# A graph network's adjacency ring: ten places of one pair of chunks in place of five places of a quad

## The chip, the cores and the metric

The kernel runs on the 8 cores of one Trainium2 chip. Each core computes 512 of the 4096 output rows, with no traffic between the cores. The metric is the time of one execution on the device in microseconds, of the slowest core.

## What is computed

Two message-passing layers over one 4096 x 4096 adjacency matrix, all in float32, each with a layer norm and a relu ahead of it and a residual around it:

```python
h = relu(layernorm(x))                                   # x: 4096 x 128
inv_deg = 1 / (sum(adj, axis=1) + beta)
x = x + inv_deg[:, None] * (adj @ h + beta[:, None] * h) @ kernel + bias
h = relu(layernorm(x))
messages = h @ W_msg + b_msg
logits = (messages @ W_q) @ (messages @ W_k).T / sqrt(128) + gate_bias
gates = sigmoid(logits) * adj * adj
updated = relu(concat([h, gates @ messages]) @ W_upd + b_upd)
x = x + layernorm(updated) * ln_gamma + ln_beta
```

The first layer needs `adj @ h` and the row sums for all 4096 rows, since every row's message enters the second; of the second layer a core computes its own 512 rows. So each core reads the whole matrix once (64 MB), and its own block of rows a second time for the gates (8 MB).

## The kernel before

The first layer goes through 8 blocks of 512 rows (`b`), the core's own first. In a block the 4096 columns are 32 chunks of 128, two chunks are a unit (`k` from 0 to 15), and two units are a quad. The host has laid the matrix out transposed and by quad, so that one load brings 128 partitions of 8 KB each, 1 MB.

**The ring.** `adj` holds RING = 5 quads. SP issues every load of a quad (line 357), in order. From the sixth on it first waits in `tile_done` (line 352 and its neighbours) until both units of the quad five places back are done with: until their native product or their low part is through, and VectorE has summed them into the degrees. Each place has one semaphore. The consumers wait in `landed` (line 301), all for the quad, whichever of its units they need; VectorE waits at the first unit of a quad alone. SP issues the loads of x and of the weights between the quads, too. A queue works in order: while SP waits for one place, no later load is issued, though its place may be free.

**A unit** goes one of two ways. A native unit (all of block 0, eight of block 1, units 14 and 15 of every later block) is multiplied in float32 straight from the ring (line 405). A split unit is rounded by ScalarE to `tile_hi` (`adj_hi`, line 629), the rest is taken by GpSimd (`adj_lo`, line 1018) or, for two or three units of a block, VectorE (`part_lo`, line 840) to `tile_lo`, and TensorE makes three faster products of it (lines 388, 389, 392). The rounded tiles are in a ring of their own of five. VectorE adds every unit to the degree sums in PSUM (`add_degrees`, lines 826 and 829), each addition behind the last.

**The epilogue** of a block (projection, residual, layer norm, relu, turn, message) runs in the next block, in steps at places that tables of unit numbers set: `PE_TURN = 9` is the transpose of h2 on TensorE (line 446), which waits for ScalarE's relu, `ACT_RELU = 11` (line 661). Every engine works through its own program in order; ScalarE splits unit 11 ahead of that relu. The gates of the own rows (6 of the 8 groups) run beside blocks 2 to 7: ScalarE issues their loads on its own queue (line 606, half a quad each, into `gate_adj`), and TensorE adds them up at line 496, at units 11 and 14. The last two groups come through the ring after the last block.

Of the kernel before, what the change touches and what calls it, by code (L numbers as in the profile page):

```python
# [27 lines left out]
QUADS = CHUNKS // QUAD  # L28
PAIR = 2
UNITS = CHUNKS // PAIR  # L30
RING = 5
TILE_RING = 5
LN_EPS = 1e-5

# [11 lines left out]
GROUP_START = [g * QUAD for g in range(GROUPS)]  # L46
GROUP_SIZE = [QUAD] * GROUPS

X_AFTER_QUAD = {0: (1, 2), 1: (3,), 2: (4,), 3: (5,), 4: (6,), 5: (7,)}
FIRST_WEIGHT_AFTER_QUAD = 7  # L50
WEIGHTS_AFTER_QUAD = 9
ROWS_AFTER_QUAD = 14


GATED_FROM = 2
# [32 lines left out]
def native(b, k):  # L88
    return k in NATIVE.get(b, ())
# [26 lines left out]
def gnn_kernel(nc, x, adj_t, weights, rows, cols, out):  # L116
    ctx = ExitStack()
    with ctx:
        def sb(name, shape, dt=F32):
            return ctx.enter_context(nc.sbuf_tensor(name, shape, dt))  # L120
# [5 lines left out]
            return ctx.enter_context(nc.semaphore(name))  # L126


        adj = sb("adj", [P, RING, QUAD, W])
        gate_adj = sb("gate_adj", [P, QUAD, W])  # L130
        tile_hi = sb("tile_hi", [P, TILE_RING, PAIR, W], F32R)
        tile_lo = sb("tile_lo", [P, TILE_RING, PAIR, W], F32R)
# [127 lines left out]
        def by_chunk(ap):  # L260
            return ap.rearrange("p (a f) -> p a f", a=QUAD)

        def adj_unit(b, k):
            return adj[:, (b * QUADS + k // 2) % RING, k % 2 * PAIR:(k % 2 + 1) * PAIR, :]

        def gate_tile(x):

            if x < IN_STREAM:
                return gate_adj[:, :, :]
            return adj[:, (BLOCKS * QUADS + x - IN_STREAM) % RING, :, :]  # L270

        def gate_pair(x, pr):
            return gate_tile(x)[:, pr * PAIR:(pr + 1) * PAIR, :]

        def logits_of(m):

# [22 lines left out]
        def landed(eng, d):  # L299

            eng.wait_ge(adj_landed[d % RING], 16 * (d // RING + 1))

        def gate_pair_landed(eng, x, pr):
            if x < IN_STREAM:
                eng.wait_ge(gate_adj_landed[pr], 16 * (x + 1))
            else:
                landed(eng, BLOCKS * QUADS + x - IN_STREAM)

        def adj_ready(eng, b, k):

            landed(eng, b * QUADS + k // 2)

        def wait_lo(eng, unit):
            if unit in LO_POOL:
                eng.wait_ge(lo_pool_ready, LO_POOL.index(unit) + 1)
            else:
                eng.wait_ge(lo_vector_ready, LO_VECTOR.index(unit) + 1)
# [24 lines left out]
        @block.sync  # L342
        def _(sp):
            def tile_done(d):

                b, q = d // QUADS, d % QUADS
                for k in (2 * q, 2 * q + 1):
                    if native(b, k):
                        sp.wait_ge(native_used, NATIVES.index((b, k)) + 1)
                    else:  # L350
                        wait_lo(sp, (b, k))
                sp.wait_ge(deg_added, b * DEG_OPS + 2 * q + 1)

            def load(d, b, q):
                if d >= RING:
                    tile_done(d - RING)
                sp.dma_start(adj[:, d % RING, :, :], adj_t[b, q]).then_inc(adj_landed[d % RING], 16)

            def load_x(g):
                sp.dma_start(group_cols(x1, g), group_cols(x, g)).then_inc(x_landed[g], 16)  # L360

            load_x(0)
            for d in range(BLOCKS * QUADS):
                load(d, d // QUADS, d % QUADS)
                for g in X_AFTER_QUAD.get(d, ()):
                    load_x(g)
                if d == FIRST_WEIGHT_AFTER_QUAD:
                    sp.dma_start(BIAS0, rows[0:F].partition_broadcast(P)).then_inc(bias_landed, 16)
                    sp.dma_start(W0, weights[:, 0, :]).then_inc(w0_landed, 16)
                if d == WEIGHTS_AFTER_QUAD:  # L370
                    sp.dma_start(w_sb[:, 1:6, :], weights[:, 1:6, :]).then_inc(w_landed, 16)
                if d == ROWS_AFTER_QUAD:
                    sp.dma_start(rows_sb[:, F:4 * F + 1], rows[F:4 * F + 1].partition_broadcast(P)).then_inc(
                        rows_landed, 16)
            for x_tail in range(IN_STREAM, BLOCKS):
                load(BLOCKS * QUADS + x_tail - IN_STREAM, 0, x_tail)
            for half in range(2):
                sp.wait_ge(out_ready, half + 1)
                sp.dma_start(half_cols(out, half), half_nodes(node_a, 0, half).rearrange("p a f -> p (a f)")).then_inc(
                    out_stored, 16)  # L380
            sp.wait_ge(out_stored, 32)
# [416 lines left out]
        def _(dve):  # L798
# [17 lines left out]
            def add_degrees(b, k):  # L816

                if k == 0:
                    return
                if k == 1 or k % 2 == 0:  # L820
                    adj_ready(dve, b, k)
                here = adj_unit(b, k)
                if k == 1:
                    if b:
                        dve.wait_ge(deg_done, b)
                    dve.tensor_tensor(deg_ps[:, :, :], adj_unit(b, 0), here, ALU.add).then_inc(deg_added, 1)
                    return
                dve.wait_ge(deg_added, b * DEG_OPS + k - 1)
                dve.tensor_tensor(deg_ps[:, :, :], deg_ps[:, :, :], here, ALU.add).then_inc(deg_added, 1)  # L829
# [252 lines left out]
```

## Time and profile before

| | |
|---|---|
| median of 3 runs | 318.55 us (317.52 to 318.66) |
| the profiled execution: its time | 318.75 us |
| its span, on the slowest core (6) | 316.9 us |
| spans of the eight cores | 311.5 to 316.9 us |
| TensorE busy | 290.2 us (92%) |
| VectorE / GpSimd / ScalarE busy | 249.8 / 243.1 / 194.6 us |
| read from memory by a core | 78.27 MB, 248 GB/s over the span |
| issues of a quad | 66, of 1024 KB each, median 10.9 us to landing |

Busy time is the time in which an engine had an instruction in work; TensorE's is modelled, and a TensorE that is busy may still run below its peak. The chain of waits follows the work back from the last instruction to what released it, and again from there. In it and in the waits, a name such as "ACT tile_hi L629" is an engine (PE is TensorE, DVE VectorE, ACT ScalarE, POOL GpSimd, SP the engine that issues most loads), the tile that it writes and the line. A q behind an engine's name is its sequencer, which waits and issues; "issue" is time in which the engine waited for nothing that the profile shows.

### The profile page before, as it was taken

What the parts mean: (1) busy time and instruction counts of PE and PEld (TensorE: products, weight loads), DVE (VectorE), ACT (ScalarE), POOL (GpSimd) and SP (SyncE); (2) the same over time, 40 slices, a digit from 0 to 9 for tenths busy, and PEclk for the clock granted to TensorE, in tenths of its full rate; (3) what the DMA queues carried; (4) which work ended last, traced back from release to release, by engine and by line L of the source; (5) the groups of instructions that cost most, each with busy time, mean ns of one, the idle gap of its engine ahead of it and who ended that gap; (6) DMA issues with size and microseconds to landing.
All of it is one profiled execution on the core that took longest, in us unless ns stands there. A gap on an engine that the chain in (4) does not pass through costs nothing.

```text
span 316.9 us, 3725 instructions; the slowest of 8 cores (311.5 to 316.9 us)
## 1 busy us (share of the span) xinstructions
PE 290.2 (92%) x1185; PEld 200.6 (63%) x1185; DVE 249.8 (79%) x373; ACT 194.6 (61%) x288; POOL 243.1 (77%) x166
## 2 busy tenths in 40 slices
PE   7699889769997899999998999999999999999991
PEld 6343345537685657886686658765786668866551
DVE  1486964897989986998878986999699877994734
ACT  4355531563869564796449755896479645974631
POOL 2565860797899999997999979997999999960302
PEclk9979999979999999999999999999999999999997
DMA  7999999878599746999399929997599929950000
GB/s 166 265 394 228 343 299 352 291 265 278 190 333 382 255 157 181 300 351 363 66 274 345 388 122 228 331 349 289 161 304 369 344 75 292 337 241 0 2 0 33
DMA packets 13411, 78.76 MB, mean 249 GB/s; under 512 B 1616, under 2 KB 2256, under 8 KB 4944
## 3 DMA queue, kind: packets, MB, share of 16 engines
q1 hardware_dynamic: 11520, 72.23, 67.5%
q10 hardware_dynamic: 1872, 6.31, 7.1%
q8 instruction: 9, 0.15, 0.2%
q14 instruction: 10, 0.08, 0.1%
HBM read 78.27 MB, written 0.26 MB: 248 GB/s over the span
## 4 chain that ended last, share of the span: by engine, by line
PE 50%; DMA 17%; POOL 17%; DVE 7%; ACT 3%; SPq 2%; issue 2%; POOLq 0%; DVEq 0%; ACTq 0%
POOL tile_lo L1018 13%; DMA adj<-in_adj_t 10%; PE agg_ps L392 8%; PE gate_agg_ps L496 8%; PE agg_ps L388 7%; PE agg_ps L389 7%; DMA x<-in_x 7%; PE agg_ps L405 6%; DVE deg_ps L829 3%; ACT tile_hi L629 2%; DVE tile_lo L840 2%; PE scr L451 2%; PE logit_ps L388 2%; PE logit_ps L392 1%; PE logit_ps L389 1%
## 5 line engine op out<-in xcount | busy, mean ns | idle before, releaser
L1018 POOL TENSOR_TENSOR tile_lo<-adj,tile_hi 128x1024 fp32r<-128x1024 f32 x72 | 186.4, 2618 | 23.5 <-ACT tile_hi L629 23.3
L829 DVE TENSOR_TENSOR deg_ps<-deg_ps,adj 128x1024 f32<-128x1024 f32 x112 | 137.4, 1227 | 10.5 <-DMA adj<-in_adj_t 6.0
L629 ACT ACTIVATE tile_hi<-adj 128x1024 fp32r<-128x1024 f32 x92 | 95.5, 1054 | 43.4 <-DMA adj<-in_adj_t 22.9
L392 PE MATMUL agg_ps<-tile_lo,h_hi 128*128 128x512 f32 x184 | 73.4, 399 | 8.9 <-POOL tile_lo L1018 8.9
L388 PE MATMUL agg_ps<-tile_hi,h_hi 128*128 128x512 f32 x184 | 77.1, 419 | 0.7 <-ACT tile_hi L629 0.7
L405 PE MATMUL agg_ps<-adj,msg 128*128 128x512 f32 x144 | 67.7, 613 | 5.2 <-DMA adj<-in_adj_t 5.2
L389 PE MATMUL agg_ps<-tile_hi,h_lo 128*128 128x512 f32 x184 | 72.0, 391 | 0.0
L405 PEld LDWEIGHTS agg_ps<-adj,msg 128*128 128x128 f32 x144 | 27.4, 197 | 36.6 <-issue 28.3
L392 PEld LDWEIGHTS agg_ps<-tile_lo,h_hi 128*128 128x128 f32 x184 | 34.7, 189 | 19.9 <-POOL tile_lo L1018 12.8
L840 DVE TENSOR_TENSOR tile_lo<-adj,tile_hi 128x1024 fp32r<-128x1024 f32 x20 | 40.1, 2005 | 2.2 <-ACT tile_hi L629 2.1
L388 PEld LDWEIGHTS agg_ps<-tile_hi,h_hi 128*128 128x128 f32 x184 | 34.8, 189 | 9.6 <-issue 3.7
L389 PEld LDWEIGHTS agg_ps<-tile_hi,h_lo 128*128 128x128 f32 x184 | 34.8, 189 | 8.7 <-issue 2.2
L991 POOL TENSOR_SCALAR ve_sb<-mean_var_sb 128x4 f32<-128x4 f32 (+1 forms) x11 | 6.3, 569 | 28.4 <-DVE mean_var_sb L809 27.9
L615 ACT ACTIVATE msg<-x,agg_sb 128x128 f32<-128x128 f32 x32 | 13.2, 482 | 17.5 <-POOL agg_sb L1001 17.5
L496 PE MATMUL gate_agg_ps<-gate_adj,msg 128*128 128x512 f32 x48 | 22.6, 592 | 0.0
L704 ACT ACTIVATE logit_ps<-logit_ps,rows_sb 128x1024 f32<-128x1024 f32 x14 | 15.0, 1068 | 5.9 <-PE logit_ps L392 5.9
L805 DVE BATCH_NORM_STATS2 agg_sb<-x 128x6 f32<-128x128 f32 x32 | 7.0, 281 | 13.7 <-DMA x<-in_x 13.7
L496 PEld LDWEIGHTS gate_agg_ps<-gate_adj,msg 128*128 128x128 f32 x48 | 9.1, 190 | 11.1 <-issue 10.8
L845 DVE TENSOR_TENSOR inv_deg<-agg_ps,cols_sb 128x4 f32<-128x4 f32 x8 | 1.3, 159 | 18.5 <-PE scr L439 14.2
L991 POOL TENSOR_SCALAR agg_sb<-agg_sb 128x4 f32<-128x4 f32 x8 | 2.8, 345 | 15.4 <-DVE agg_sb L809 15.4
L892 DVE TENSOR_TENSOR gate_adj<-gate_adj,logit_ps 128x1024 f32<-128x1024 f32 x12 | 14.5, 1210 | 0.0
L654 ACT ACTIVATE agg_sb<-agg_ps 128x512 f32<-128x512 f32 x7 | 4.2, 600 | 14.6 <-PE agg_ps L405 14.6
(114 smaller groups left out, 350.3 us busy)
## 6 DMA issues: line engine op xcount, KB each, us to landing
adj<-in_adj_t SPq DMA_DIRECT2D x66, 1024.0 KB, 10.9
gate_adj<-in_adj_t ACTq DMA_DIRECT2D x12, 512.0 KB, 10.2
x<-in_x SPq DMA_DIRECT2D x8, 256.0 KB, 14.0
w_sb<-in_weights SPq DMA_DIRECT2D x1, 320.0 KB, 16.1
out<-node_a SPq DMA_DIRECT2D x2, 128.0 KB, 1.7
rows_sb<-in_rows SPq DMA_DIRECT2D x1, 192.5 KB, 12.5
rows_sb<-in_rows SPq DMA_DIRECT2D x1, 64.0 KB, 16.6
w_sb<-in_weights SPq DMA_DIRECT2D x1, 64.0 KB, 15.5
```

Source lines behind the costliest of these rows:

```text
L388: pe.matmul(dst, w_hi, m_hi, start=start, stop=False)
L389: pe.matmul(dst, w_lo, m_hi, start=False, stop=False)
L392: return pe.matmul(dst, w_hi, m_lo, start=False, stop=stop)
L405: mm = pe.matmul(dst, msg[:, c, :], adj_unit(b, k)[:, i, :], start=start, stop=stop)
L496: mm = pe.matmul(gate_agg_ps[:, :], msg[:, c, :], gate_pair(x, pr)[:, i, :], start=c == 0, stop=c == CHUNKS - 1)
L615: i = act.activation(msg[:, c, :], x1[:, c, :], ACT.Relu, bias=shift[:, n:n + 1], scale=rstd[:, n:n + 1])
L629: act.activation(tile_hi[:, tile_slot(unit), :, :], adj_unit(b, k), ACT.Copy).then_inc(hi_ready, 1)
L704: act.activation(logits_of(m)[:, :, :], logits_of(m)[:, :, :], ACT.Sigmoid, bias=GATE_BIAS, scale=float(F) ** -0.5).then_inc(sig_ready, 1)
L829: dve.tensor_tensor(deg_ps[:, :, :], deg_ps[:, :, :], here, ALU.add).then_inc(deg_added, 1)
L840: dve.tensor_tensor(tile_lo[:, s, :, :], adj_unit(b, k), tile_hi[:, s, :, :].bitcast(F32), ALU.subtract).then_inc(lo_vector_ready, 1)
L892: dve.tensor_tensor(gate_pair(x, pr), gate_pair(x, pr), logits_of(m)[:, :, :], ALU.mult).then_inc(gate_ready, 1)
L1018: pool.tensor_tensor(tile_lo[:, s, :, :], adj_unit(b, k), tile_hi[:, s, :, :].bitcast(F32), ALU.subtract).then_inc(lo_pool_ready, 1)
```

## The change

RING becomes 10 and a place one pair of chunks, a unit; the ring's bytes stay. Each unit is loaded by a DMA of its own, 128 partitions of 4 KB at a stride of 8 KB, has its own semaphore, and is handed back by itself: SP waits for that unit's product or low part and its degree sum. The order of the bytes stays, and x and the weights keep their places in it (the tables now count units). TensorE, ScalarE and GpSimd run the same instructions in the same order. VectorE waits for a landing at every unit.

```diff
--- before.py
+++ after.py
@@ -28,7 +28,7 @@
 QUADS = CHUNKS // QUAD
 PAIR = 2
 UNITS = CHUNKS // PAIR
-RING = 5
+RING = 10
 TILE_RING = 5
 LN_EPS = 1e-5
 
@@ -46,10 +46,10 @@
 GROUP_START = [g * QUAD for g in range(GROUPS)]
 GROUP_SIZE = [QUAD] * GROUPS
 
-X_AFTER_QUAD = {0: (1, 2), 1: (3,), 2: (4,), 3: (5,), 4: (6,), 5: (7,)}
-FIRST_WEIGHT_AFTER_QUAD = 7
-WEIGHTS_AFTER_QUAD = 9
-ROWS_AFTER_QUAD = 14
+X_AFTER = {1: (1, 2), 3: (3,), 5: (4,), 7: (5,), 9: (6,), 11: (7,)}
+FIRST_WEIGHT_AFTER = 15
+WEIGHTS_AFTER = 19
+ROWS_AFTER = 29
 
 
 GATED_FROM = 2
@@ -126,7 +126,7 @@
             return ctx.enter_context(nc.semaphore(name))
 
 
-        adj = sb("adj", [P, RING, QUAD, W])
+        adj = sb("adj", [P, RING, PAIR, W])
         gate_adj = sb("gate_adj", [P, QUAD, W])
         tile_hi = sb("tile_hi", [P, TILE_RING, PAIR, W], F32R)
         tile_lo = sb("tile_lo", [P, TILE_RING, PAIR, W], F32R)
@@ -260,17 +260,22 @@
         def by_chunk(ap):
             return ap.rearrange("p (a f) -> p a f", a=QUAD)
 
+        def load_of(b, k):
+
+            return b * UNITS + k
+
         def adj_unit(b, k):
-            return adj[:, (b * QUADS + k // 2) % RING, k % 2 * PAIR:(k % 2 + 1) * PAIR, :]
-
-        def gate_tile(x):
+            return adj[:, load_of(b, k) % RING, :, :]
+
+        def tail_load(x, pr):
+
+            return BLOCKS * UNITS + PAIR * (x - IN_STREAM) + pr
+
+        def gate_pair(x, pr):
 
             if x < IN_STREAM:
-                return gate_adj[:, :, :]
-            return adj[:, (BLOCKS * QUADS + x - IN_STREAM) % RING, :, :]
-
-        def gate_pair(x, pr):
-            return gate_tile(x)[:, pr * PAIR:(pr + 1) * PAIR, :]
+                return gate_adj[:, pr * PAIR:(pr + 1) * PAIR, :]
+            return adj[:, tail_load(x, pr) % RING, :, :]
 
         def logits_of(m):
 
@@ -304,11 +309,11 @@
             if x < IN_STREAM:
                 eng.wait_ge(gate_adj_landed[pr], 16 * (x + 1))
             else:
-                landed(eng, BLOCKS * QUADS + x - IN_STREAM)
+                landed(eng, tail_load(x, pr))
 
         def adj_ready(eng, b, k):
 
-            landed(eng, b * QUADS + k // 2)
+            landed(eng, load_of(b, k))
 
         def wait_lo(eng, unit):
             if unit in LO_POOL:
@@ -343,37 +348,38 @@
         def _(sp):
             def tile_done(d):
 
-                b, q = d // QUADS, d % QUADS
-                for k in (2 * q, 2 * q + 1):
-                    if native(b, k):
-                        sp.wait_ge(native_used, NATIVES.index((b, k)) + 1)
-                    else:
-                        wait_lo(sp, (b, k))
-                sp.wait_ge(deg_added, b * DEG_OPS + 2 * q + 1)
-
-            def load(d, b, q):
+                b, k = d // UNITS, d % UNITS
+                if native(b, k):
+                    sp.wait_ge(native_used, NATIVES.index((b, k)) + 1)
+                else:
+                    wait_lo(sp, (b, k))
+                sp.wait_ge(deg_added, b * DEG_OPS + max(k, 1))
+
+            def load(d, b, k):
                 if d >= RING:
                     tile_done(d - RING)
-                sp.dma_start(adj[:, d % RING, :, :], adj_t[b, q]).then_inc(adj_landed[d % RING], 16)
+                sp.dma_start(adj[:, d % RING, :, :],
+                             adj_t[b, k // 2][:, k % 2 * PAIR:(k % 2 + 1) * PAIR, :]).then_inc(adj_landed[d % RING], 16)
 
             def load_x(g):
                 sp.dma_start(group_cols(x1, g), group_cols(x, g)).then_inc(x_landed[g], 16)
 
             load_x(0)
-            for d in range(BLOCKS * QUADS):
-                load(d, d // QUADS, d % QUADS)
-                for g in X_AFTER_QUAD.get(d, ()):
+            for d in range(BLOCKS * UNITS):
+                load(d, d // UNITS, d % UNITS)
+                for g in X_AFTER.get(d, ()):
                     load_x(g)
-                if d == FIRST_WEIGHT_AFTER_QUAD:
+                if d == FIRST_WEIGHT_AFTER:
                     sp.dma_start(BIAS0, rows[0:F].partition_broadcast(P)).then_inc(bias_landed, 16)
                     sp.dma_start(W0, weights[:, 0, :]).then_inc(w0_landed, 16)
-                if d == WEIGHTS_AFTER_QUAD:
+                if d == WEIGHTS_AFTER:
                     sp.dma_start(w_sb[:, 1:6, :], weights[:, 1:6, :]).then_inc(w_landed, 16)
-                if d == ROWS_AFTER_QUAD:
+                if d == ROWS_AFTER:
                     sp.dma_start(rows_sb[:, F:4 * F + 1], rows[F:4 * F + 1].partition_broadcast(P)).then_inc(
                         rows_landed, 16)
             for x_tail in range(IN_STREAM, BLOCKS):
-                load(BLOCKS * QUADS + x_tail - IN_STREAM, 0, x_tail)
+                for pr in range(2):
+                    load(tail_load(x_tail, pr), 0, 2 * x_tail + pr)
             for half in range(2):
                 sp.wait_ge(out_ready, half + 1)
                 sp.dma_start(half_cols(out, half), half_nodes(node_a, 0, half).rearrange("p a f -> p (a f)")).then_inc(
@@ -817,8 +823,9 @@
 
                 if k == 0:
                     return
-                if k == 1 or k % 2 == 0:
-                    adj_ready(dve, b, k)
+                if k == 1:
+                    adj_ready(dve, b, 0)
+                adj_ready(dve, b, k)
                 here = adj_unit(b, k)
                 if k == 1:
                     if b:
```

**SP, at the start of the program.** `x` are the groups of the features, `adj` the ring's loads, `native_used` the units that TensorE has multiplied from the ring. Before:

```order
L360 DMA x<-in_x 128x512
L357 DMA adj<-in_adj_t 128x2048
L360 DMA x<-in_x 128x512 x2
L357 DMA adj<-in_adj_t 128x2048
L360 DMA x<-in_x 128x512
L357 DMA adj<-in_adj_t 128x2048
```

and now:

```order
L365 DMA x<-in_x 128x512
L361 DMA adj<-in_adj_t 128x1024 x2
L365 DMA x<-in_x 128x512 x2
L361 DMA adj<-in_adj_t 128x1024 x2
L365 DMA x<-in_x 128x512
L361 DMA adj<-in_adj_t 128x1024 x2
```

Where one load of 128 x 2048 stood, two of 128 x 1024 stand; nothing has changed places.

**SP, around the end of block 3.** Each row is a load and what it waits for of the place that it fills. Before:

```order
L357 DMA adj<-in_adj_t 128x2048 [waits deg_added,lo_pool_ready]
L357 DMA adj<-in_adj_t 128x2048 [waits deg_added,native_used]
L357 DMA adj<-in_adj_t 128x2048 [waits deg_added,lo_pool_ready]
L357 DMA adj<-in_adj_t 128x2048 [waits deg_added,lo_vector_ready,lo_pool_ready]
L357 DMA adj<-in_adj_t 128x2048 [waits deg_added,lo_pool_ready]
```

and now:

```order
L361 DMA adj<-in_adj_t 128x1024 [waits deg_added,lo_pool_ready] x2
L361 DMA adj<-in_adj_t 128x1024 [waits deg_added,native_used] x2
L361 DMA adj<-in_adj_t 128x1024 [waits deg_added,lo_pool_ready] x3
L361 DMA adj<-in_adj_t 128x1024 [waits deg_added,lo_vector_ready]
L361 DMA adj<-in_adj_t 128x1024 [waits deg_added,lo_pool_ready] x3
```

The load that waited for both native units at the end of a block is two loads, the first of which waits for unit 14 alone.

**VectorE, at the turn from block 0 to block 1.** `adj_landed` has the ring's place behind it. Before:

```order
L829 TENSOR_TENSOR deg_ps<-deg_ps,adj 128x1024 [waits deg_added,adj_landed2]
L829 TENSOR_TENSOR deg_ps<-deg_ps,adj 128x1024 [waits deg_added]
L834 TENSOR_TENSOR deg_sb<-deg_ps,deg_sb 128x512 [waits deg_copied]
L826 TENSOR_TENSOR deg_ps<-adj 128x1024 [waits deg_done,adj_landed3]
L829 TENSOR_TENSOR deg_ps<-deg_ps,adj 128x1024 [waits deg_added,adj_landed4]
L829 TENSOR_TENSOR deg_ps<-deg_ps,adj 128x1024 [waits deg_added]
```

and now:

```order
L836 TENSOR_TENSOR deg_ps<-deg_ps,adj 128x1024 [waits deg_added,adj_landed4]
L836 TENSOR_TENSOR deg_ps<-deg_ps,adj 128x1024 [waits deg_added,adj_landed5]
L841 TENSOR_TENSOR deg_sb<-deg_ps,deg_sb 128x512 [waits deg_copied]
L833 TENSOR_TENSOR deg_ps<-adj 128x1024 [waits deg_done,adj_landed7,adj_landed6]
L836 TENSOR_TENSOR deg_ps<-deg_ps,adj 128x1024 [waits deg_added,adj_landed8]
L836 TENSOR_TENSOR deg_ps<-deg_ps,adj 128x1024 [waits deg_added,adj_landed9]
```

The addition of an odd unit waits for its own landing besides the addition before it; the order is the same.

## Rows read from the trace of the kernel before

**Rows 1.** The page's head: the span, and the engines' busy time.
```profile
span 316.9 us, 3725 instructions; the slowest of 8 cores (311.5 to 316.9 us)
...
PE 290.2 (92%) x1185; PEld 200.6 (63%) x1185; DVE 249.8 (79%) x373; ACT 194.6 (61%) x288; POOL 243.1 (77%) x166
```

**Rows 2.** Stretches of core 6; last three numbers: PE clock, DMA share, GB/s.
```profile
8.00:54.00 46.00, 40.08 (x112) 19.17 (x112) 30.80 (x75) 18.66 (x44) 24.83 (x38) 0.96 0.99 312
148.00:154.00 6.00, 6.00 (x20) 3.16 (x19) 5.87 (x6) 3.31 (x4) 4.98 (x2) 1.00 0.34 143
154.00:164.00 10.00, 10.00 (x57) 8.54 (x56) 6.99 (x19) 4.73 (x5) 9.92 (x6) 1.00 0.81 178
```

**Rows 3.** Chain of waits from 37.8 to 67 us: start us, us, what.
```profile
37.80 16.25 DMA adj<-in_adj_t
54.07 2.01 ACT tile_hi L629 x2
56.11 2.54 DVE tile_lo L840
...
66.82 0.79 PE agg_ps L392
```

**Rows 4.** Waits of PE from 155 to 260 us: total us, times, longest.
```profile
PE agg_ps L446 <- ACT node_a L661: 1.5, 2, 1.0
PE agg_ps L392 <- POOL tile_lo L1018: 1.1, 3, 0.6
```

**Rows 5.** Timeline of PE, then the chain, around the end of block 3.
```profile
149.04 1.88 PE L405 MATMUL agg_ps<-adj,msg 128*128 128x512 f32 x4
...
152.48 1.88 PE L405 MATMUL agg_ps<-adj,msg 128*128 128x512 f32 x4
...
154.43 0.33 SPq L357
...
154.86 15.17 DMA adj<-in_adj_t
```

**Rows 6.** Timeline of ScalarE in block 4: the splits of two quads.
```profile
164.39 1.06 ACT L629 ACTIVATE tile_hi<-adj 128x1024 fp32r<-128x1024 f32 x1 [2.06 <-DMA adj<-in_adj_t]
...
170.05 2.01 ACT L629 ACTIVATE tile_hi<-adj 128x1024 fp32r<-128x1024 f32 x2 [0.53 <-DMA adj<-in_adj_t]
```

**Rows 7.** DMA queues of core 6, then core 7; the loads issued by 38 us.
```profile
q1 hardware_dynamic: 11520, 72.23, 67.5%
q10 hardware_dynamic: 1872, 6.31, 7.1%
...
q1 hardware_dynamic: 11520, 72.23, 70.9%
q10 hardware_dynamic: 1872, 6.31, 5.5%
...
adj<-in_adj_t SPq DMA_DIRECT2D x11, 1024.0 KB, 15.6
```

**Rows 8.** SP's issues in the start; all quad loads from issue to landing.
```profile
2.57 0.94 SPq L357 DMA_DIRECT2D adj<-in_adj_t  x1
...
DMA to landing us min/median/max: 5.8/10.9/20.1
```

**Rows 9.** Chain on VectorE in block 5; its wait-only instructions.
```profile
210.86 0.03 issue
210.88 0.02 DVEq L828
210.91 0.04 issue
210.95 1.24 DVE deg_ps L829
212.19 0.02 issue
...
L828 DVEq EVENT_SEMAPHORE  x56: 21/21/21, 17.2 to 281.7; - x56
```

## The prediction

> **What bounds the kernel now.** I read the spans first, then the chain of waits in order of time, then the stretches, and the waits of single engines last. The profiled execution took 318.75 us against a span of 316.9 us on core 6, the slowest [rows 1], so 1.85 us lie around it. The median of the runs is 318.55 us, 0.2 us below that execution; the sum is made against 318.75.
>
> There are two regimes. The first is the start. The DMA engines are 0.99 busy from 8 to 54 us [rows 2], and the work follows them: the 11th quad is issued at 37.80 us and lands 16.25 us later, ScalarE splits its two units one after the other (2.01 us for both), VectorE takes the second one's low part at 56.11, then the epilogue of block 0 runs over VectorE and GpSimd, and TensorE resumes at 66.82 us [rows 3]. The reader is to see that every step there hands on to another engine, so that a shift of this landing shifts all that follows. The second regime is the rest, in which TensorE is nearly always busy: between 155 and 260 us it waits 2.6 us in all [rows 4]. Of that, 1.5 us are the turn of h2, which waits for ScalarE's relu.
>
> Those 1.5 us come from the ring. At the end of block 3 its two native units are multiplied from 149.04 and from 152.48 us on, 1.88 us each, with a gate aggregate between them. The quad that takes their place is issued only when both are done, at 154.43; the next one, whose place has long been free, stands behind it on SP, is issued at 154.86 and lands 15.17 us later [rows 5]. The DMA engines are 0.34 busy from 148 to 154 us, and then move only 178 GB/s until 164 [rows 2]. ScalarE waits 2.06 us for the first of these quads and 0.53 us for the next [rows 6], both ahead of the relu in its order.
>
> **The change, part by part.**
>
> *Smaller packets in the start.* The bytes and their order stay. Before the 54 us point 11 quads are issued [rows 7], each now two pairs, with packets of half the size. What a 4 KB packet costs against an 8 KB one no row shows cleanly. The nearest are the accounts of the two queues: q1 moves nearly all its bytes in 8 KB packets, q10 the gate loads in 4 KB ones at the stride that the pairs will have. On core 6, q1 took 67.5% of 316.9 us for 72.23 MB, 2.96 us a MB, and q10 7.1% for 6.31 MB, 3.57 us a MB: 20% dearer. On core 7, the fastest (311.5 us [rows 1]), q1 comes to 3.06 and q10 to 2.72 us a MB: 11% cheaper [rows 7]. Where and beside what a packet runs so counts more than its size. The ends are +20% and -11%; I take 6%, between them and on the dearer side, since the slowest core sets the time. A quad is 1.049 MB, so 3.10 us of DMA time; 11 quads by 3.10 by 0.06 is **+2.05 us** (-3.7 to +6.8) on the landing at 54.05 us.
>
> *Earlier use of the first half.* A pair can be used when it has landed. The first unit of a quad so comes half a quad earlier, about 0.52 MB at 312 GB/s [rows 2], 1.7 us; but the chain runs through the second unit, whose bytes come no earlier. What it gains is its place on ScalarE: its split began 1.0 us after the landing because the first unit's stood before it (half of 2.01) [rows 3]. **-1.0 us** (-1.0 to 0). The start's net is +1.05 us. TensorE's earlier native units in blocks 0 and 1 gain nothing at the end, as GpSimd holds it up until 66.82 anyway.
>
> *SP.* Before the ring is full it issues five more loads, at up to 0.94 us each [rows 8]. The transfers already queued hide this (share 0.99; an early load takes 15.6 us to land [rows 7]). Uncovered it would be 4.7 us; I cost it at nothing. Later two issues of some 0.4 us (154.43 to 154.86 [rows 5]) take the place of one, while 1 MB takes 3.1 us to move: nothing either.
>
> *The stall at a block's end.* The load that follows the first native unit now goes out at about 151.0 instead of 154.43 us, into engines that are two thirds idle. Half a MB less then stands in the queue, 2.9 us at 178 GB/s, and each first half comes earlier besides. This is more than ScalarE's 2.06 and 0.53 us, even with 6% on the 3 MB in question (0.6 us). So the turn's waits go: **-1.5 us** [rows 4]. The ends are 0 (what is late next may be GpSimd, which holds TensorE up for the other 1.1 us there) and -2.6 (all of it).
>
> *VectorE's waits.* Each odd unit's degree sum now carries two waits, so an instruction that only waits stands before it, as it does before the even ones now (56 of them). In the chain the gap before a degree sum is 0.09 us with one (0.03, 0.02 and 0.04) and 0.02 without [rows 9]: 0.07 us each. 56 more are 3.9 us of VectorE's time. On the path stand one in the start and some five in the stretches where the chain is VectorE's, around 211 us and its like; the rest lies beside TensorE. **+0.4 us** (0.1 to 3.9).
>
> Sum: 318.75 + 2.05 - 1.0 - 1.5 + 0.4 = **318.7 us**.
>
> The Trainium skill speaks against the change: "DMA: Bandwidth & Descriptors", section "Rules for kernel authors", wants at least 1 MiB per DMA, and its section "Anatomy of one DMA" fits 2.0 us fixed plus the bytes by 436 GB/s to a DMA of the GpSimd path. By that rule, as an estimate, each of the 11 quads would cost 2.0 us more, 22 us in all, and the sum would be about 339 us. The trace of before does not agree that the fixed part is paid one load after another, as its loads overlap [rows 7]. The fourth rival below is what it would take.
>
> **The rivals.**
>
> 1. *The packets are free and the ring's gain is whole.* For it: core 7's account. Against it: core 6's. 318.75 - 1.0 - 1.5 + 0.4 = **316.7 us**. Chance 0.26.
>
> 2. *Smaller packets slow the start* (slower than before). The place is the stretch up to 54 us, where nothing hides DMA time. For it: q10's account on core 6 and the share of 0.99. It decides from where the delay D of the landing passes D - 1.0 - 1.5 + 0.4 > 1.4, so D > 3.5 us, a price of 10%. At 15%, D is 5.1 us and the stall's gain falls to about 1.2: 318.75 + 5.1 - 1.0 - 1.2 + 0.4 = **322.0 us**; at 20%, 323.8. Chance 0.26.
>
> 3. *VectorE becomes the bound.* It is busy 79% of the span [rows 1], and the chain runs through it around 211 us [rows 9]. If all 56 waits counted, 3.9 us in place of 0.4: **322.2 us**. Against it: TensorE waits for ScalarE and GpSimd there, not for VectorE [rows 4]. Chance 0.04.
>
> 4. *Each transfer pays its fixed part in series.* The shortest load took 5.8 us from issue to landing [rows 8], 2.7 more than its 3.10 of DMA time. 11 more such parts make 29.7 us: 318.75 + 29.7 - 1.0 = **347 us**. Against it: 11 quads landed within 54 us though each took 15.6 us, so these parts overlap three or four deep [rows 7]. Chance 0.02.
>
> **How the numbers follow.** A measurement of this kernel can tell some 0.5% from no change, 1.6 us. The forecast, a price of 3 to 10%, holds 0.42, and its own range is 317.6 to 320.1 us. Rival 1 is faster (0.26); 2, 3 and 4 are slower (0.32). The range of 316.2 to 322.0 us takes in the forecast, nearly all of rival 1 and the cheaper half of rival 2, and leaves out about 0.2: the dearer prices, half of rival 3, rival 4, and a price below nothing.
>
> **What would show it.** In the profile after, q1's time per MB on core 6 gives the price directly: 2.96 us before, 3.14 by the forecast, no more than before by rival 1, over 3.26 by rival 2. ScalarE's first split in block 1 should start near 54.4 us (half a quad earlier, D later), the second about 56.1, and TensorE should resume from GpSimd near 67.9. After the end of block 3 the first pair should be issued some 3.4 us ahead of the second, ScalarE's waits for loads after 140 us should fall below 3 us, and the turn's 1.5 us should be gone. VectorE should show 112 instructions that only wait at its degree sums. The prediction is wrong if the 22nd pair lands later than 58 us or no later than 54, or if the turn still waits when the loads are there.

## The result and the profile after

The changed kernel took 321.51 us in the median of its runs, against 318.61 us for the kernel before, measured again beside it: a ratio of 1.0091, with a 95% interval of 1.0067 to 1.0115. It is slower by 0.9%; 318.7 us had been forecast, with a range up to 322.0. All ratios in this document are of undisturbed runs alone, so that two medians need not give exactly the ratio beside them. The profiled execution took 322.76 us.

The cores come first. Each row is a core's span and its mean granted TensorE clock:

```profile
core 0: 312.9 us, clock 0.990
core 1: 314.9 us, clock 0.983
core 2: 318.8 us, clock 0.978
core 3: 320.8 us, clock 0.986
core 4: 312.7 us, clock 0.985
core 5: 316.7 us, clock 0.981
core 6: 315.9 us, clock 0.982
core 7: 317.7 us, clock 0.981
```

Core 6, on which the prediction was worked out, has become 1.0 us faster (316.9 before). Core 3 had taken 312.4 us and takes 320.8 now. The mean of the eight spans went from 314.1 to 316.3 us, the largest from 316.9 to 320.8. Which core is the last changes from one execution to the next: in the five executions of the changed kernel it was core 3, 4, 6, 5 and 4, and in ten of the kernel before on one chip core 3 alone took from 311.6 to 316.8 us. So core 3 below stands for the late side of an execution and not for a property of that core, and a part of its 8.4 us is chance. The means over the cores carry the comparison.

**Core 6 did nearly what was forecast.** The stretches of core 6 after the change, with the columns of [rows 2], the last three numbers being PE clock, DMA share and GB/s:

```profile
8.00:54.00 46.00, 37.34 (x90) 16.26 (x89) 30.87 (x75) 19.19 (x46) 24.29 (x38) 0.93 0.98 297
148.00:154.00 6.00, 6.00 (x20) 3.23 (x19) 5.47 (x6) 3.68 (x5) 4.62 (x2) 1.00 0.58 188
154.00:164.00 10.00, 10.00 (x56) 8.50 (x55) 7.08 (x18) 5.80 (x7) 10.00 (x5) 1.00 0.86 284
```

Its queue q1 (packets, MB, share of 16 engines), which answers to [rows 7]:

```profile
q1 hardware_dynamic: 21024, 72.23, 74.7%
```

Timelines of core 6, SP's two issues at the end of block 3 and ScalarE's first splits in block 1, which answer to [rows 5] and [rows 3]:

```profile
151.26 0.33 SPq L361 DMA_DIRECT2D adj<-in_adj_t  x1
...
154.69 0.33 SPq L361 DMA_DIRECT2D adj<-in_adj_t  x1
...
55.07 2.26 ACT L635 ACTIVATE tile_hi<-adj 128x1024 fp32r<-128x1024 f32 x2 [4.46 <-DMA adj<-in_adj_t]
```

The chain of waits of core 6 (start us, us, what):

```profile
42.38 13.88 DMA adj<-in_adj_t
56.26 0.02 issue
56.28 1.07 ACT tile_hi L635
```

And the waits of its PE from 155 to 260 us, as in [rows 4]:

```profile
PE agg_ps L398 <- POOL tile_lo L1025: 1.6, 3, 0.7
```

The pair that the chain waits for lands at 56.26 us, where the quad had landed at 54.05: 2.2 us later, and 2.05 had been forecast. The first split starts at 55.07 (54.4 forecast), the second at 56.28 (56.1). TensorE resumes at 67.82 (67.9), 1.00 us later than before. At the end of block 3 the first pair is issued 3.43 us ahead of the second (3.4 forecast), the DMA engines' share from 148 to 154 us is 0.58 in place of 0.34, they move 284 in place of 178 GB/s until 164, and the turn's 1.5 us are gone from PE's waits. ScalarE's waits for loads after 140 us, 9.4 us before, are 1.8 us, below the 3 us that were forecast. One mark points the other way: q1's time per MB on core 6 is 74.7% of 315.9 us by 72.23 MB, 3.27 us. The forecast had 3.14, and rival 2 over 3.26.

**Core 3 did not.** The kernel before on core 3, stretches with the same columns:

```profile
8.00:54.00 46.00, 40.18 (x113) 19.18 (x113) 32.12 (x76) 21.06 (x47) 25.60 (x39) 0.96 0.99 313
80.00:110.00 30.00, 26.18 (x122) 20.45 (x121) 28.57 (x35) 22.81 (x32) 29.65 (x16) 1.00 0.87 286
148.00:154.00 6.00, 6.00 (x25) 3.83 (x24) 5.86 (x5) 2.11 (x4) 6.00 (x4) 1.00 0.30 74
```

ScalarE's first split of block 1 there, before:

```profile
52.03 2.01 ACT L629 ACTIVATE tile_hi<-adj 128x1024 fp32r<-128x1024 f32 x2 [6.51 <-DMA adj<-in_adj_t]
```

And the changed kernel on core 3, its stretches:

```profile
8.00:54.00 46.00, 37.54 (x108) 17.78 (x109) 31.00 (x75) 19.07 (x45) 24.68 (x38) 1.00 1.00 300
80.00:110.00 30.00, 26.25 (x121) 19.36 (x119) 24.57 (x32) 23.16 (x32) 26.54 (x15) 1.00 0.97 271
148.00:154.00 6.00, 6.00 (x24) 3.81 (x23) 5.20 (x6) 5.11 (x7) 3.95 (x3) 1.00 0.96 252
```

Timelines of ScalarE (blocks 1 and 2) and PE (its turn in block 2) on core 3, after the change; in brackets the idle time before and what ended it:

```profile
55.08 1.06 ACT L635 ACTIVATE tile_hi<-adj 128x1024 fp32r<-128x1024 f32 x1 [9.14 <-DMA adj<-in_adj_t]
56.34 1.06 ACT L635 ACTIVATE tile_hi<-adj 128x1024 fp32r<-128x1024 f32 x1 [0.20 <-DMA adj<-in_adj_t]
...
95.65 1.06 ACT L635 ACTIVATE tile_hi<-adj 128x1024 fp32r<-128x1024 f32 x1 [1.71 <-DMA adj<-in_adj_t]
...
99.62 1.06 ACT L635 ACTIVATE tile_hi<-adj 128x1024 fp32r<-128x1024 f32 x1 [1.72 <-DMA adj<-in_adj_t]
...
107.69 0.66 PE L452 MATMUL agg_ps<-ident,node_a 128*128 128x128 f32 x4 [1.41 <-ACT node_a L667]
```

The chain of waits that ended last on core 3 after the change:

```profile
42.21 18.87 DMA adj<-in_adj_t
61.09 0.02 issue
61.11 1.07 ACT tile_hi L635
```

The waits of its PE from 125 to 300 us:

```profile
PE agg_ps L398 <- POOL tile_lo L1025: 1.4, 3, 0.7
PE agg_ps L452 <- ACT node_a L667: 1.1, 1, 1.1
```

The reader is to see three things. The start moves 300 in place of 313 GB/s with the DMA engines' share at 1.00, and the first split begins 3.05 us later; a load issued at 42.21 us takes 18.87 us, and ScalarE waits for it again. Then block 2, in which the kernel before had DMA time to spare (0.87), has next to none (0.97, at 271 GB/s): ScalarE waits twice more for loads, and a turn waits 1.41 us. And core 3 had no wait of the turn to lose: before the change PE waited only 1.4 us there from 125 to 300 us, all for GpSimd. After it, a turn waits 1.1 us there as well (0.3 us on core 7), so the turn's waits went on core 6 but not on every core.

Over the eight cores the start gives 302.5 GB/s in the mean, 314.4 before, and from 80 to 110 us the DMA engines' share is 0.97 in the mean, 0.87 before. A core's split begins at 54.1 us in the mean (52.2 before), its second one at 55.5, which puts the delay of the landing at 3.3 us, and block 2 begins 2.5 us later, block 3 2.8 (each from its first product by the diagonal tile). The mean span is 2.2 us longer, so little of the loss comes back. The repeat of the change among the experiments agrees: there the mean of the eight spans is 316.0 us over five executions, against 313.2 us over ten of the kernel before. Of the 3.3 us by which its last core is later, 2.8 are on the mean core, too. The time per MB of q1, its share times the span by 72.23 MB, is 3.28 us in the mean over the cores, against 3.05 before.

### The profile page after: what moved, and what is told of

Its sections match the earlier page's. It is cut to its first block, busy times and chain, and to the rows that moved or that the text cites. A ratio compares the mean times of both kernels' runs of the same rounds, so it can differ in the third digit from the quotient of the medians.

```text
span 320.8 us, 3908 instructions; the slowest of 8 cores (312.7 to 320.8 us)
## 1 busy us (share of the span) xinstructions
PE 290.6 (91%) x1185; PEld 200.2 (62%) x1185; DVE 249.6 (78%) x373; ACT 195.8 (61%) x288; POOL 241.8 (75%) x166
## 3 DMA queue, kind: packets, MB, share of 16 engines
q1 hardware_dynamic: 21024, 72.23, 75.8%
## 4 chain that ended last, share of the span: by engine, by line
PE 36%; DMA 26%; POOL 18%; DVE 10%; issue 4%; ACT 3%; SPq 1%; POOLq 0%; DVEq 0%; ACTq 0%
DMA adj<-in_adj_t 17%; POOL tile_lo L1025 14%; DMA x<-in_x 9%; PE gate_agg_ps L502 6%; PE agg_ps L398 5%; DVE deg_ps L836 5%; PE agg_ps L411 5%; PE agg_ps L395 5%; PE agg_ps L394 5%; ACT tile_hi L635 2%; POOL ve_sb L1002 1%; PE scr L457 1%; POOL ve_sb L998 1%; PE logit_ps L394 1%; PE scr L445 1%
## 5 line engine op out<-in xcount | busy, mean ns | idle before, releaser
L1025 POOL TENSOR_TENSOR tile_lo<-adj,tile_hi 128x1024 fp32r<-128x1024 f32 x72 | 184.1, 2583 | 27.6 <-ACT tile_hi L635 27.6
L847 DVE TENSOR_TENSOR tile_lo<-adj,tile_hi 128x1024 fp32r<-128x1024 f32 x20 | 35.8, 1792 | 3.5 <-ACT tile_hi L635 3.5
L998 POOL TENSOR_SCALAR ve_sb<-mean_var_sb 128x4 f32<-128x4 f32 (+1 forms) x11 | 5.3, 481 | 26.8 <-DVE mean_var_sb L815 26.2
L833 DVE TENSOR_TENSOR deg_ps<-adj 128x1024 f32<-128x1024 f32 x8 | 14.2, 1776 | 3.2 <-DMA adj<-in_adj_t 2.1
L998 POOL TENSOR_SCALAR agg_sb<-agg_sb 128x4 f32<-128x4 f32 x8 | 1.9, 233 | 17.2 <-DVE agg_sb L815 17.1
```

The costliest lines, as they stand in the source:

```text
L847: dve.tensor_tensor(tile_lo[:, s, :, :], adj_unit(b, k), tile_hi[:, s, :, :].bitcast(F32), ALU.subtract).then_inc(lo_vector_ready, 1)
L1025: pool.tensor_tensor(tile_lo[:, s, :, :], adj_unit(b, k), tile_hi[:, s, :, :].bitcast(F32), ALU.subtract).then_inc(lo_pool_ready, 1)
```

## The experiments

Each kernel below ran beside the kernel before on the same chip. The ratios are to that, with their 95% intervals. The edits are cut to their main lines; the indices and the counts of the waits that follow from them are left out.

**Packets of 4 KB alone.** The kernel before, with one DMA per quad, but the halves of the ring apart in SBUF:

```diff
-        adj = sb("adj", [P, RING, QUAD, W])
+        adj = sb("adj", [P, 2, RING, PAIR, W])
-  sp.dma_start(adj[:, d % RING, :, :], adj_t[b, q])
+  sp.dma_start(adj[:, :, d % RING, :, :],
+               adj_t[b, q].rearrange("p (h a) w -> p h a w", h=2))
```

> The kernel before, with one change: the ring's buffer is laid out so that the two pairs of a quad lie apart, so each of the 66 quad loads is still one DMA with one wait and one release, but moves packets of 4 KB. Theory P (the size of the packets costs DMA time in the start): as dear in the start as the change was, the landing of the 11th quad about 3 us later than the 54.05 us of before on the mean core, and none of the ring's gains, so slower than before by 2.5 to 3.5 us, 321 to 322 us, q1's time per MB up by 7 to 10%. Theory C (the number of DMAs costs, by issue and completion): as before, 318.6 us within 0.8. Theory R (handing back by pair keeps all eight cores' queues full and they contend): as before, too.

Measured: 325.48 us, 1.0157 (1.0122 to 1.0192). This is more than the whole change costs. The first split starts at 54.3 us in the mean, 2.1 us later than before, and the turn's waits are still there (2.3 us on core 0). Yet q1's time per MB over the span stays at 3.06 us. So cutting the packets costs time, but the account that I meant to read the price from does not show it. The rate of the start does: 302.8 GB/s in the mean over the cores, as low as in the change.

**Two DMAs of 8 KB packets,** of 64 partitions each, to double the DMAs and keep the packets:

```diff
+  for h in range(2):
+      rows_h = slice(h * P // 2, (h + 1) * P // 2)
+      sp.dma_start(adj[rows_h, d % RING, :, :], adj_t[b, q][rows_h])
```

> The kernel before, with each quad loaded by two DMAs of 64 partitions each: packets stay at 8 KB, the DMAs are 132, the wait and the release stay by quad. Theory P: as before, 318.6 us within 1. Theory C: slower by 2 to 3.5 us like the change, 320.6 to 322. Theory R: as before.

Measured: 386.37 us, 1.2037 (1.1986 to 1.2088), which none of the three theories expected. The page's rows of DMA share and GB/s in 40 slices:

```profile
DMA  7999999999999999999999999999999999998000
GB/s 165 206 201 208 201 219 211 223 226 210 229 215 211 235 227 228 205 226 230 230 216 218 227 232 224 203 245 233 233 230 253 251 255 232 231 223 180 2 0 27
```

The engines are busy throughout and move some 200 to 250 GB/s: half the partitions to a DMA costs far more than the DMA count could, and this kernel says nothing on the count. The Trainium skill, "SBUF — State Buffer", section "Door 1: The DMA port swizzle", has a load of partitions 0 to 63 reach 8 of the 16 ports, 196 GB/s at 1 MiB; the 206 GB/s over this span agree with it in size.

**Two pair DMAs, waited for and handed back by quad.** The loads of the change without its finer ring:

```diff
+  for h in range(2):
+      pair_h = slice(h * PAIR, (h + 1) * PAIR)
+      sp.dma_start(adj[:, d % RING, pair_h, :], adj_t[b, q][:, pair_h])
```

> The kernel before, with each quad loaded by two DMAs of one pair each (packets of 4 KB, 132 DMAs), waited for and handed back by quad. Theory P: like packets_4k, 321 to 322 us. Theory C: slower by 2 to 3.5 us, too; if both cost, more than packets_4k by what two_dmas_8k costs. Theory R (only the release by pair costs): as before, 318.6 us. If this one is slower than the changed kernel's 321.5, the difference is what waiting and handing back by pair gives back.

Measured: 331.36 us, 1.0291 (1.0242 to 1.0341). Theory R, by which this kernel would run as before, is out. The loads alone cost 2.9%, and the finer ring gives about 2% back, since the change stands at 1.0091. Beside 4 KB packets in one DMA (1.0157), the second DMA or its place in memory costs another 1.3%.

**Quads in blocks 0 and 1, pairs from block 2 on,** in the changed kernel:

```diff
+        def by_quad(d):
+            return d < 32
```

> The changed kernel, but the first 16 quads (blocks 0 and 1) come by one DMA of 1 MB each again, into two neighbouring places, waited for and freed together; from block 2 on all is by pair. Theory P: the start costs nothing more, the block-end stalls stay shorter as in the change (some 1 us on the slowest cores), VectorE's waits cost some 0.3 us: 317.5 us, between 316.8 and 318.5. Theory C: the same sign, since the DMAs of the start are gone as well. Theory R: most of the loss stays, 320 us or more.

Measured: 319.37 us, 0.9985 (0.9957 to 1.0012). The loss is gone: it sits in the first two blocks. That the pairs gain anything later is not clear. In the profiled execution, of 322.8 us, the start moves 311.9 GB/s in the mean. But q1 takes 3.28 us a MB over the span, as in the change, and nothing is lost: that account does not follow the time.

**Pairs in blocks 0 and 1 alone,** the counterpart (`return d >= 32`):

> The counterpart of quads_early: the first 32 units (blocks 0 and 1) come by pair, from block 2 on every quad comes by one DMA of 1 MB and is waited for and freed together. If the change's loss is all in the start: slower than before by 0.9 to 1.4%, more than the changed kernel's 0.9% since the later gain is missing, the third low part of GpSimd some 2 us later than before on the mean core. If the loss is in the later blocks (0.2% faster in quads_early was then luck): as before within 0.4%.

Measured: 323.69 us, 1.0170 (1.0137 to 1.0202). Pairs in the first two blocks cost more than pairs everywhere, so later pairs give some 0.7% back where the start is late (the change stood at 1.0104 on this chip). In the profiled execution, with 327.9 us the longest of its six, the start moves 304.2 GB/s in the mean, and q1 is at 3.05 us a MB, as before the change, with all of the loss in place.

**One pair of loads in each block,** the ones that replace units 14 and 15:

```diff
+        def by_quad(d):
+            return d < 32 or d % 16 not in (8, 9)
```

> The ring by pair, but every quad by one DMA of 1 MB, waited for and freed together, except the quad that takes the place of a block's last two native units (from block 2 on): that one comes as two pairs, the first issued as soon as unit 14 is multiplied. My theory of the stall (what helps in the later blocks is this one early issue): the turn's waits for the relu after 125 us (up to 2.7 us on a core before) go, faster than before by 0.2 to 0.6%. Rival (what helps is the hand-back by pair everywhere, or the stall's length is set by contention after it): as before within 0.2%, the turn's waits stay on some cores.

Measured: 318.10 us, 1.0006 (0.9985 to 1.0027). The early issue alone brings nothing, and waits of the turn remain on some cores (1.1 us on core 0). It had little to gain: in the kernel of `dve_waits` below, whose loads are those of the kernel before, the profile on this chip shows 0.3 to 0.5 us of such waits, on three cores. How long this stall is so differs between executions or chips, and its 1.5 us on core 6 were not met again.

**Packets of 2 KB,** one DMA per quad, the ring as `[P, QUAD, RING, W]`:

> The dose after packets_4k: one DMA per quad, but its packets are of 2 KB (the four chunks lie apart in the ring's buffer). packets_4k was slower by 1.6% (5 us) with 128 packets more per quad. A price per packet: 384 more, three times 5 us, slower by 4 to 5.5%, 334 to 338 us. If what cost there was the layout in the buffer or a fixed thing, not the packets' number: slower by 1.2 to 2% again.

Measured: 327.12 us, 1.0277 (1.0231 to 1.0322). That lies between the two expectations. Beside 1.0157 on the other chip, another halving adds 1.2%, where a price per packet would have added about 3%. The start moves 304.2 GB/s in the mean, no less than with packets of 4 KB.

**VectorE's waits alone,** in the kernel before:

```diff
-                if k == 1 or k % 2 == 0:
-                    adj_ready(dve, b, k)
+                adj_ready(dve, b, k)
```

> The kernel before, in which VectorE waits for the landing at every unit's degree sum, as the changed kernel does: 56 instructions that only wait more, no load changed. My term: slower by 0.1% (0.4 us), between 0 and 0.25%. Rival 3 of the prediction (every wait counts): slower by 1.2% (3.9 us).

Measured: 318.09 us against 318.01, 1.0004 (0.9985 to 1.0023). The waits cost 0.1 us, 0.7 at most. Rival 3 is out.

**The finer ring in halves.** First the changed kernel with places handed back by quad, then with units waited for by quad:

```diff
-                if d >= RING:
+                if d >= RING and d % 2 == 0:
                     tile_done(d - RING)
+                    tile_done(d + 1 - RING)
```

> The changed kernel (pairs loaded and waited for by pair), but SP issues no pair before both units of the quad ten places back are done: the hand-back is by quad again, the use by pair stays. two_dmas_4k, with both by quad, was 2.9% slower than before and the changed kernel 0.9%, so the two together give back some 2.0%. If the earlier use gives most of it: slower than before by 1.2 to 1.8%. If the earlier hand-back gives most of it: by 2.0 to 2.9%.

```diff
-            landed(eng, load_of(b, k))
+            landed(eng, load_of(b, k - k % 2))
+            landed(eng, load_of(b, k - k % 2 + 1))
```

> The changed kernel (pairs loaded and handed back by pair), but every consumer waits until both pairs of a quad have landed: the use is by quad again, the hand-back by pair stays. If the earlier use gives most of the 2.0%: slower than before by 2.0 to 2.9%. If the earlier hand-back gives most: by 1.0 to 1.6%.

Measured: 1.0144 (1.0079 to 1.0208) and 1.0170 (1.0128 to 1.0213). Both lie between the loads alone (1.0291, on the other chip) and the change. Each half of the finer ring gives something back by itself; which gives more the intervals do not tell. That the early hand-back adds anything to the early use is not shown either, since the change's own ratio lies inside the first interval. The kernel of the change ran again beside these:

> The changed kernel itself, to have it beside the others on one chip: slower than before by 0.9%, between 0.6 and 1.2%.

Measured: 321.2 us, 1.0104 (1.0089 to 1.0119).

**Pairs that lie together in memory.** The changed kernel, with the matrix laid out by the host so that a pair's 128 packets of 4 KB stand side by side, 512 KB in a row; the gate loads, also of a pair, become contiguous with it. The device computes the same:

```diff
-                             adj_t[b, k // 2][:, k % 2 * PAIR:(k % 2 + 1) * PAIR, :])
+                             adj_t[b, k])
-    adj_by_block = a(adj).reshape(BLOCKS, W, QUADS, QUAD, P)
+    adj_by_block = a(adj).reshape(BLOCKS, W, QUADS, 2, PAIR, P)
```

> The changed kernel, with the matrix laid out in memory by pair instead of by quad (the gate loads too), so that a pair is one contiguous stretch of 512 KB and its 4 KB packets stand side by side. If the stride of 8 KB between the packets is what costs: the start's loss goes, as before within 0.3% or faster by up to 0.3%. If it is the number of packets or of DMAs: slower than before by 0.7 to 1.2%, like the change.

Measured: 316.15 us against 317.89, 0.9940 (0.9918 to 0.9962). It is the one kernel of the study that beats both. Its stretches on its slowest core, 6:

```profile
8.00:54.00 46.00, 40.41 (x113) 19.09 (x112) 32.10 (x76) 20.57 (x48) 24.56 (x39) 0.96 0.97 309
80.00:110.00 30.00, 26.74 (x125) 20.57 (x124) 27.98 (x36) 22.65 (x31) 29.67 (x16) 1.00 0.88 293
148.00:154.00 6.00, 6.00 (x22) 3.26 (x21) 5.90 (x6) 2.98 (x5) 6.00 (x2) 1.00 0.28 92
```

Its queue, and its loads (KB each, median us to landing):

```profile
q1 hardware_dynamic: 21024, 72.23, 70.4%
...
adj<-in_adj_t SPq DMA_DIRECT2D x132, 512.0 KB, 10.2
```

Its chain in the start:

```profile
38.17 15.67 DMA adj<-in_adj_t
...
63.04 2.31 POOL tile_lo L1025
...
65.40 0.79 PE agg_ps L398
```

The packets, their size and the DMAs are those of the change (21024 in 132 loads); only the addresses differ. TensorE resumes at 65.40 us, 1.4 us ahead of the kernel before and 2.4 ahead of the changed one on core 6. Block 2 has part of its spare DMA time back: 0.88 on this core, and 0.93 in the mean over the cores, where the change had 0.97 and the kernel before 0.87. ScalarE's second split begins at 52.5 us in the mean, against 55.1 in the repeat of the change. The start moves 313 GB/s in the mean over the cores. No core issues a gate load before 78.5 us, so this rate is owed to the layout of the ring's loads alone. Over the span q1 takes 3.12 us a MB, against 3.23 in the repeat of the change on the same chip. No core has a wait of the turn between 125 and 300 us, and all eight spans lie between 310.9 and 314.1 us.

## Why the prediction was right and wrong

The time lies inside the stated range, but it does not confirm the sum. The forecast itself was no change, the kernel is 0.9% slower, and what brought it there is rival 2's dearer start on the mean core, while the terms were worked out on core 6.

**Smaller packets in the start** is the step that failed, in its size and its cause. Of rival 2 it held that the start is where a dearer load hurts: quads in blocks 0 and 1 take the loss away, pairs there alone bring it all. On core 6 the term came out as forecast, 2.2 us for 2.05, but by luck: the delay of this landing runs from -1.6 us (core 4) to 6.9 us (core 5) over the cores, so that no single core tests it. The landing is 3.3 us late on the mean core, and 4.3 on core 3 (from 52.03 less 0.02, the quad's landing, to 56.34). Against 11 quads at 3.05 us a MB, 35.2 us, this is 9% and 12%, not 6%. Nor does the loss end at 54 us: on core 3 the DMA engines have next to no time to spare until 110, which the step left out, and its block 2 begins 5.8 us later. Its 8.4 us are twice the delay of that landing. The larger mistake is the core: I summed along core 6, since it was the slowest, and called that the dearer side. In ten executions of the kernel before on one chip five different cores were the slowest. Core 6's late start (54.1 us, against 52.2 in the mean) was that execution's, and a delay counted from it comes out small. In the three other profiles in which blocks 0 and 1 come by quad in packets of 8 KB (`quads_early`, `block_end_pairs`, `dve_waits`), core 6 starts its split at 52.8, 51.1 and 51.9 us, where the means are 52.8, 51.2 and 51.3. And the cause is not the size of a packet as such. With the same size and count laid side by side in memory the change is 0.6% faster than before, not 0.9% slower. Laying the pairs out by themselves takes the 8 KB stride away, so what costs in the change is that its 4 KB pieces lie at that stride. The account of q10 against q1, my source of the price, mixed both, and could not separate them. Nor is q1's time per MB over the span a measure of the loss: it is 3.28 us in the kernel with quads early, which loses nothing, and 3.05 us in the one with pairs early, which loses 1.7%. The rate of the start, 8 to 54 us, tells the two apart (311.9 and 304.2 GB/s).

The Trainium skill, "DMA: Bandwidth & Descriptors", section "Latency and other measured facts", tells of copies that slow down when their rows stand a large power of two apart in memory, and advises to lay tiles out contiguously. Its rows are 512 KiB and more apart. The runs here agree with the advice at a far smaller distance, 8 KB; they do not show that its reason is the same.

**Earlier use of the first half**, -1.0 us: right on core 6, where the landing moved by 2.2 and TensorE's return by 1.00. Waiting by quad in the changed kernel raises 1.0104 to 1.0170, 0.65% or 2.1 us, twice the term; so earlier use seems to gain in other places than this one as well.

**SP, nothing.** In the start this held where the DMA share stayed at 0.98 (core 6) and 1.00 (core 3); on cores 1 and 5 it fell from 0.99 to 0.96. How much of the 1.3% between one and two DMAs of 4 KB packets is issue and how much is memory was not separated.

**The stall at a block's end**, -1.5 us: the mechanism was right on core 6, and the term was worked out for that core alone. There the turn's waits went, and from TensorE's return to the end it gained 2.0 us (1.0 lost, 1.0 shorter in all). But in the kernel before only cores 0, 2, 4 and 6 had such waits, 0.6 to 2.7 us from 125 to 300 us; the odd cores had none. In the mean over the eight cores these waits are 0.9 us, and the sum for the mean core is 3.3 - 1.0 - 0.9 + 0.1 = 1.5 of the 2.2 us measured; the rest is not accounted for, and 1.4 us of turn's waits came up anew on cores 3 and 7. The cores with the stall were the later ones of the pairs 0-1, 2-3, 4-5 and 6-7. That one core of such a pair is late when the other is early is no accident: in 21 undisturbed executions of the kernel before on one chip, the spans of two such cores go against each other on every pair (correlation -0.5 to -0.7, where -1 is a perfect seesaw), and the later one takes 314.9 us in the mean, the earlier 311.8. What makes them do so was not looked into. Early hand-back alone, at one place a block, gained nothing (1.0006), on a chip on which the stall was short.

**VectorE's waits**, +0.4 us: 0.1 measured. The changed kernel has 112 instructions that only wait, as forecast; they lie beside other work.

**The rivals.** Rival 1, free packets, gave 316.7 us, 2.1 below the profiled execution. The change is not it, but the contiguous kernel is: 1.7 us below the kernel before. Rival 2 is the side on which the time came out: its bound of 3.5 us for the delay was nearly reached on the mean core (3.3) and passed on core 3. What it lacked was that on a core without a stall the 1.5 us are not there to subtract, so that against that core's own span the bound is D - 1.0 + 0.1 > 1.4, a D of 2.3 us. Rival 4 foresaw 347 us. The estimate from the Trainium skill, "DMA: Bandwidth & Descriptors", sections "Rules for kernel authors" and "Anatomy of one DMA", was 339 us. The trace and the runs disagree with both: 132 contiguous loads of 512 KB, 10.2 us each to landing in the median, fit into a span of 314 us only because several are under way at a time, and the kernel with them is faster than the one with 66 loads of 1 MB.

**What stays open.** One DMA per quad with its halves apart in SBUF has its 8 KB rows whole in memory, costs 1.6% all the same, and leaves q1's time per MB where it was. So it is not settled whether the order of the packets or the places in SBUF slow it. In the start `packets_4k` is as slow as the change (302.8 and 302.5 GB/s) without the stride in its loads. The start's rate fell by 4%, 1.8 us of 46, while the landing moved by 3.3 on the mean core; the rest is not accounted for. Nor was the contiguous layout tried with only the ring's or only the gates' loads in the later blocks; in the start no gate load runs.

## What to carry to other kernels

When a load is cut in two for an earlier hand-back, cut the tensor in memory as well: the finer ring was worth having (about 2% on its own loads), but only the layout made it a gain. A price read from two queues' accounts, or along the slowest core, is a price for that queue and that core. Work the sum for the mean core and for the core with the least to gain, since every core pays for the loads, and look at several executions before a core is called the slowest. A stall that goes on four cores of eight is worth at most the distance to the fifth (4.0 us here, 316.9 to 312.9, so that this bound did not decide the case).

## What the runs showed of the hardware

- Packets of 4 KB at a stride of 8 KB cost 3.23 us a MB of q1's time in the mean of the cores, the same packets side by side 3.12, on one chip. The kernel's time differs by 1.6% (321.2 and 316.15 us).
- The rate from 8 to 54 us, in the mean of the cores, goes with the loss, and q1's time per MB over the span does not. It is 314.4 GB/s in the kernel before, 312.9 with contiguous pairs and 311.9 with quads early, but 302.5 in the change, 304.2 with pairs early and 302.8 with 4 KB packets in one DMA. With 2 KB packets it is 304.2 and the loss 2.8%, so not all of a loss need lie there.
- Loads of 64 partitions moved 206 GB/s over the span with the DMA engines always busy, against 248 for the same bytes in loads of 128, and made the kernel 20% slower.
- One load per quad whose 8 KB rows go to two places of 4 KB in SBUF kept q1 at 3.06 us a MB, and the kernel was still 1.6% slower.
- The spans of cores 0 and 1, 2 and 3, 4 and 5, 6 and 7 go against each other from one execution to the next: correlation -0.5 to -0.7 in 21 executions of the kernel before, 3.1 us between the two in the mean.
- A low DMA share of a stretch is no sign of a stall by itself: 148 to 154 us has a share of 0.28 in the fastest kernel, and 0.96 on the slowest core of the changed one.
